# A three-part counting sort on one core: parts of 19, 48 and 37 rounds in place of 22, 45 and 37, with the second part counted in larger units

## The diff under test

The first part gets 19 rounds, the second 48, the third stays at 37. The sizes that hang on them follow: the first part is then counted in 15 units of 20 tiles and one of 4; the second, by `CQ[1]` = 4 quads, in 48 units of 16 tiles, three to a round, in rounds 3 to 18; the scan chunks are 76 and 96 rows, loaded in pieces of 19 and 48 rows and stored in pieces of 19 and 16. The number of chunks (4 and 8 for each direction) and of rounds that carry scans (32 and 32) stays.

```diff
-    PRS = [22, 45, 37]
+    PRS = [19, 48, 37]
...
-    CQ = [0, 3, 2]
+    CQ = [0, 4, 2]
...
-    CH = [88, 90]
+    CH = [76, 96]
...
-    LR = [22, 45]
-    SR = [11, 15]
+    LR = [19, 48]
+    SR = [19, 16]
```

## What the kernel has to compute

```python
def _L0_gnn_ref(x, edge_index, edge_attr, u, batch, W1, b1, W2, b2):
    row = edge_index[0]
    seg_sum = jax.ops.segment_sum(edge_attr, row, num_segments=N)
    seg_max = jax.ops.segment_max(edge_attr, row, num_segments=N)
    cnt = jax.ops.segment_sum(jnp.ones((edge_attr.shape[0], 1), edge_attr.dtype), row, num_segments=N)
    seg_mean = seg_sum / jnp.maximum(cnt, 1.0)
    seg_max = jnp.where(cnt > 0, seg_max, 0.0)
    h = jnp.concatenate([seg_sum, seg_max, seg_mean, u[batch]], axis=1)
    h = jax.nn.relu(h @ W1 + b1)
    return h @ W2 + b2
...
x = _layernorm(x + _L0_gnn_ref(x, edge_index, edge_attr_32, u, batch0, W1, b1, W2, b2), axis=-1)
```

## The kernel as it stood

| what | value |
| --- | --- |
| median of 3 runs | 2435.84 us (2435.15 to 2437.61) |
| profiled execution | 2434.78 us, span 2432.9 us |
| busy | PE 1798.2, PEld 1416.7, DVE 1541.0, ACT 1222.6, POOL 1791.9 us |
| chain that ended last | POOL 40%, issue 21%, DMA 19%, DVE 9%, PE 8%, ACT 2% |
| chain, by line | POOL L525 36%, POOL L582 4%, DVE L801 5%, DVE L630 1%, PE L1082 1% |

### One profiled run, no edit

The page is one execution under the profiler, slowest core; times in us unless marked ns, Lnnn a source line. Parts: engine busy times, 40 slices in busy tenths (PEclk is TensorE's granted clock), DMA queues, the critical chain, the costliest instruction groups (busy, mean ns, idle before and its releaser), DMA issues.

```text
span 2432.9 us, 49942 instructions
## 1 busy us (share of the span) xinstructions
PE 1798.2 (74%) x12453; PEld 1416.7 (58%) x12453; DVE 1541.0 (63%) x7796; ACT 1222.6 (50%) x3935; POOL 1791.9 (74%) x1886
## 2 busy tenths in 40 slices
PE   7888778788778787877778777777788787710187
PEld 6666666666666666666666556555566666510055
DVE  8666555545566666666444458677777777549577
ACT  7555455454444554455454445454545454437722
POOL 1777777777777777777777777777777777777675
PEclk7689888865676767577776757666655566665555
DMA  3111111131442344333311124555555555447522
GB/s 77 26 26 26 26 26 26 26 76 27 99 92 62 70 98 93 64 67 74 68 32 27 27 76 100 130 143 133 141 137 138 136 138 119 105 139 289 182 51 49
DMA packets 584467, 209.39 MB, mean 86 GB/s; under 512 B 541296, under 2 KB 571307, under 8 KB 583099
## 3 DMA queue, kind: packets, MB, share of 16 engines
q1 hardware_dynamic: 524794, 170.62, 28.9%
q0 software_dynamic: 59584, 37.97, 7.0%
HBM read 87.26 MB, written 121.17 MB: 86 GB/s over the span
## 4 chain that ended last, share of the span: by engine, by line
POOL 40%; issue 21%; DMA 19%; DVE 9%; PE 8%; ACT 2%; POOLq 1%; DVEq 0%; ACTq 0%; SPq 0%
POOL sorted_rows L525 36%; DMA sorted_rows<-feat,pos 10%; DMA feat<-in_edge_attr 9%; DVE sc L801 5%; POOL sc L582 4%; PE banks L1147 2%; DVE sc L630 1%; PE banks L1082 1%; PE banks L1139 1%; ACT table L1296 1%; PE banks L1128 1%; PE banks L1126 1%; PE banks L1118 1%; DVE picked L748 1%; POOLq L523 1%
## 5 line engine op out<-in xcount | busy, mean ns | idle before, releaser
L525 POOL DMA_INDIRECT sorted_rows<-feat,pos x1629 | 1564.2, 960 | 499.2 <-issue 446.3
L1147 PE MATMUL banks<-table,work 128*128 128x98 f32 x3328 | 960.7, 383 | 1.2 <-DVE picked L734 1.2
L1139 PE MATMUL banks<-work 128*128 128x98 bf16 x1664 | 447.4, 269 | 413.5 <-ACT table L1296 412.1
L748 DVE SCALAR_TENSOR_TENSOR picked<-banks,work 128x98 f32<-128x98 f32 x1632 | 325.1, 256 | 665.1 <-PE banks L1148 657.4
L1147 PEld LDWEIGHTS banks<-table,work 128*128 128x128 f32 x3328 | 736.5, 273 | 1.5 <-DVE picked L734 1.4
L1139 PEld LDWEIGHTS banks<-work 128*128 128x128 bf16 x1664 | 205.7, 124 | 639.5 <-ACT table L1296 633.1
L1296 ACT ACTIVATE table<-banks 128x98 f32<-128x98 f32 x1664 | 423.0, 254 | 158.5 <-PE banks L1139 149.3
L801 DVE TENSOR_TENSOR_SCAN sc<-banks,xs 128x91 f32<-128x91 f32 (+3 forms) x1920 | 489.0, 328 | 2.1
L1148 PE MATMUL banks<-work,earlier 128*128 128x98 bf16 x1664 | 451.7, 271 | 0.0
L1287 ACT ACTIVATE earlier<-banks 128x512 bf16<-128x512 f32 x416 | 248.4, 597 | 373.6 <-PE banks L1128 373.1
L1283 ACT ACTIVATE loT<-banks 128x512 bf16<-128x512 bf16 x416 | 246.3, 592 | 151.9 <-PE banks L1118 139.0
(11 more groups left out here) (170 smaller groups left out, 1508.1 us busy)
## 6 DMA issues: line engine op xcount, KB each, us to landing
scanned_pairs<-sc SPq DMA_DIRECT2D x96, 480.0 KB
sorted_rows<-feat,pos POOLq DMA_INDIRECT x1661
feat<-in_edge_attr SPq DMA_DIRECT2D x415, 64.0 KB
xs<-sorted_rows SPq DMA_DIRECT2D x32, 742.5 KB
scanned_pairs<-sc SPq DMA_DIRECT2D x64, 352.0 KB
scanned_rows<-sc SPq DMA_DIRECT2D x4, 4032.0 KB
xs<-sorted_rows SPq DMA_DIRECT2D x32, 363.0 KB
xs<-sorted_rows SPq DMA_DIRECT2D x4, 2079.0 KB
```

The lines of the kernel that those rows point to most:

```text
L525: g.indirect_dma_start(rows_dram[ph], bass.IndirectOffsetOnAxis(pos[0:parts, j, k:k + 1], 0), feat[0:parts, j, k, :], None).then_inc(s_sca ...
L748: nc.vector.scalar_tensor_tensor(out=picked[:, k, :], in0=pG[:, j % 2, k * NT:(k + 1) * NT], scalar=1.0, in1=oh_hi[:, j, :, k], op0=ALU.mu ...
L1139: mm(C, oh_lo[:, j, :, k], oh_hi[:, j, :, k], start=False, stop=True, skip_group_check=True).then_inc(s_C, 1)
L1147: mm(row, loTf[:, j % 2, k, :], table[:, k % 2, :], start=True, stop=False)
```

## On the chip

New time over old: 0.9984, so close to no change.

The changed kernel takes 2431.49 us in the median of 17 runs (2429.88 to 2433.53), the kernel before 2435.15 us in 17 runs beside it (2432.9 to 2437.61). The ratio is 0.9984, with a 95% interval of 0.9978 to 0.9990: between 2.4 and 5.4 us faster, 3.7 us in the medians.

The account below looks back on a forecast made before the run. The prediction took GpSimd's scatters, one every 1.26 us, to bound the kernel from first to last scatter, so only the head could shrink: 4.1, 0.8 and 0.2 us, 5.1 us off 2435.84, gives 2430.7 us, range 2428.5 to 2435.0 us.

Parts of the forecast that it names:

- The size of the head's saving: In the head, before any scatter, counting the smaller first part was to take 5.1 us less in sum.
- a unit of 20 tiles: In the head, VectorE's two one-hot builds set 2.06 us a unit; 17 units to 15 removes 4.1 us.
- the shorter odd unit: At the head's end, the odd unit shrinks from 12 tiles to 4, its matmuls to a third: 0.8 us less.
- splitting fewer keys: In the head, splitting 304 instead of 352 columns of keys saves perhaps 0.2 us.
- That it all reaches the end: Scatters and the tail behind them keep their length, so the head's 5.1 us comes off the whole time.
- That the scatters keep their length: From first to last scatter GpSimd is the bound, one every 1.26 us; their number does not change.
- That the larger units fit in the slack: In the second part's counting, added matmuls take 1.3 us a round, within ScalarE's 3.5 us a round of slack.
- GpSimd starving in the counting rounds: Slack used up, 16 rounds each 0.6 us over: 9.6 us lost against 5.1 gained, 2440.3 us; chance of slower 0.10.
- Faster by over 0.2%: Whole kernel: gain just at the 4.9 us bound; chances 0.52 faster, 0.38 within 0.2%, 0.10 slower.

## Review

### Why the prediction was nearly right, and where it missed

**The main cause.** Before a row can be scattered, the first part has to be counted, and three rounds less of it end that counting earlier. No other effect of the change was shown to move the time, though about 1 us of the saving does not arrive. The counts were complete at 46.5 to 46.9 us in four traces with the first part at 22 rounds, and at 41.62 and 41.70 us with 19 rounds, 5.0 us earlier; the kernel went from 2435.15 to 2431.49 us. With extra one-hot builds put into the head of the changed kernel, 5.2 us of them, it became 5.7 us slower. Giving the first part 25 rounds moved the counts 5.6 us the other way and the time by 6.2 us.

**The size of the head's saving: right, one term of it by luck.** The forecast took 2.06 us for a unit of 20 tiles, two units less, 0.8 us for the shorter odd unit and 0.2 us for splitting fewer keys, 5.1 us in all. The traces have 4.90 us, and 5.0 us in the means. In the first trace of each kernel the first one-hot build starts 0.07 us earlier (the keys, 0.2 in the forecast), and from there to the odd unit it is 36.3 us before and 32.2 us after, 4.0 us for the two units. The shorter odd unit was forecast from TensorE's 12 matmuls, but these do not end the counting: they end 0.57 us before the counts are complete, and 0.45 us with 4 of them. What ends it is VectorE's queue, where the two one-hot builds of the odd unit take 1.54 us before and 0.61 us after. That is 0.9 us, near the forecast 0.8 us only because both shrink with the unit. VectorE's steps behind these builds took 0.15 us more.

**That it all reaches the end: roughly so, with a part that was missed.** The forecast took no account of the serial work between the complete counts and the first scatter, which left it at a fixed length. This stretch took 4.69 to 5.13 us with 19 or 22 rounds in the first part, and 6.48 us in the trace with 25 rounds, where TensorE had its lower clock (granted 0.50) all through it. In the first trace of the changed kernel it took 5.08 us at a granted 0.73, against 4.69 us at 0.84 before, so 0.4 of the 4.9 us were lost there. That is spread and not a cost of the change: the second traces have 4.80 and 4.71 us, and the means are 4.9 us with either split, so that the first scatter is 5.0 us earlier in the mean. The Trainium skill, TensorE: Matmul & The Clock Gate, Part 1: The HAM clock gate, has TensorE throttled to 1.2 GHz by default and released to 2.4 GHz by activity. The levels agree with this case: 2.67 us of TensorE's work at 1.00 became 4.33 us at 0.50.

**That the scatters keep their length: right.** The forecast was one scatter each 1.26 us whatever the engines around GpSimd do. From the first to the last it took 2109.3 and 2107.0 us before and 2108.9 and 2111.3 us after. What differed was the run: two traces of one program are 2.3 and 2.4 us apart. How steady the pace is, the scatters of the kernel before show in three stretches (GpSimd's busy time, count, granted clock of TensorE, DMA share, GB/s):

```profile
120.00:500.00 380.00, 289.15 (x299) 0.84 0.14 26
500.00:1380.00 880.00, 667.51 (x698) 0.68 0.31 66
1420.00:2130.00 710.00, 534.67 (x559) 0.62 0.53 125
```

That is 1.27, 1.26 and 1.27 us a scatter by these counts, with 26 or with 125 GB/s beside them. The Trainium skill, DMA: Bandwidth & Descriptors, SWDGE vs HWDGE vs iDMA, has the descriptors of DMAs that GpSimd issues computed in software on GpSimd. The trace agrees in that GpSimd is busy 0.96 us for each, at either load of the queues.

**That the larger units fit in the slack: right in outcome, wrong in size.** The forecast took 12 more matmuls of 0.107 us, 1.3 us a round, against 3.5 us a round in which ScalarE waited for a finished scatter, and so left 2.2 us. When the kernel before counted its second part in units of 16 tiles in place of 12, with nothing else changed, it took 2438.39 us against 2438.58 us, so they cost nothing that the runs can see; but ScalarE's wait fell from 49.7 to 0.4 us in 220 us, and all of the slack was gone, not a third. Both terms were off. The added matmuls were only one cost: VectorE builds the larger one-hots ahead of them (53.6 us became 69.1 us in 220 us), and TensorE waited 11.9 us for these in place of 0.4 us. And the 3.5 us was no measure of how much faster than GpSimd the loop could run. That is read from the lead, the time by which the positions of four tiles are ready before their first scatter: with units of 12 tiles it grew by 1.4 us a round in one trace and 1.0 us in another, until it stood at about 14 us. With units of 16 tiles it grew no more: in one trace of the changed kernel it lay at 8 us, and in the other it fell to 5 us. With units of 24 tiles it fell by almost 4 us a round to 0.7 us; then a round took 23.9 us against GpSimd's 20.2, and the kernel was 22.6 us slower. GpSimd starving in the counting rounds, the way in which the forecast could have come out slower, was thus one step away.

**Faster by over 0.2%: not reached.** The forecast was 2430.7 us, 5.1 us under a time of before of 2435.84 us. Against 2435.15 us, which more runs gave, the measured difference is 3.7 us, and 3.8 us in a second comparison of 11 runs. Between this and the head's 5.0 us lies about 1 us. Both intervals (2.4 to 5.4 us, and 1.5 to 5.9 us) hold the head's gain whole, so it may be nothing. But the changed kernel with its head made as long as before (counts complete at 46.91 us) was 1.9 us slower than the kernel before, with an interval of 0.2 to 4.6 us, which speaks for a real cost. It may lie in the stretch behind the last scatter: 273.2 us in the mean of three traces with the changed split, 272.4 us in four with the split of before, with ranges that touch at 272.6 us. Parts of 25, 42 and 37 rounds have 273.2 us there too, which a shorter first part cannot explain. This stays open. The larger units alone made no difference that shows, 2438.39 us against 2438.58 us, with an interval from 1.7 us faster to 2.7 us slower.

### What to carry to other kernels

Where one engine issues at a fixed pace from its first work item to its last, the time is the start of that train plus its length: look for what delays the first item, and expect a microsecond saved there to be one at the end. Work moved out of the head into the train is free only while the producers keep up, and their slack is not the idle time of one engine less the busy time of one instruction: count what every engine in the loop has to add, follow the lead of the producers over the consumer from round to round, and try the next size up to see how near the edge is. A gain of 0.2% is of the size of the spread of single runs, so the stretches of several traces are needed beside the times, and even they left the last microsecond open here.

### What the runs showed of the hardware

- GpSimd's indirect scatters of 128 rows of 132 bytes go out every 1.26 us (0.96 us busy, 0.30 us between), at DMA shares of 0.14 to 0.53 alike. Over 1661 scatters two executions of one program differ by 2.3 to 2.4 us in this stretch.
- With more counting matmuls beside the same sorting work TensorE's granted clock was mostly higher, not lower. From 200 to 300 and from 300 to 400 us it was 0.80 to 0.87 in two traces with 36 counting matmuls a round (mean 0.84), 0.85 or 0.91 in three traces with 48 (mean 0.89), and 0.93 from 300 to 350 us with 72. VectorE's one-hots grew along with the matmuls. The rows of the first traces of the kernel before, then of the changed one:

```profile
200.00:300.00 100.00, 78.65 (x690) 63.80 (x691) 59.81 (x260) 50.55 (x161) 76.14 (x79) 0.87 0.14 26
300.00:400.00 100.00, 79.58 (x661) 64.78 (x661) 58.54 (x250) 50.34 (x157) 76.22 (x79) 0.82 0.14 26
```

```profile
200.00:300.00 100.00, 79.58 (x717) 65.53 (x728) 65.23 (x247) 47.82 (x156) 76.13 (x79) 0.91 0.14 26
300.00:400.00 100.00, 79.69 (x714) 65.21 (x723) 65.33 (x253) 48.10 (x156) 76.11 (x78) 0.91 0.14 26
```

- Overloaded producers do not slow the consumer at once: with twice the counting in a round, GpSimd still issued 40 scatters from 300 to 350 us, as at full pace, and 35 from 400 to 450 us, when the lead of the positions over their scatters had fallen from 13.6 to 0.7 us; 16 scatters then took 23.9 us in place of 20.2.
